# Turn fractions from ScalarE and a product with minus the identity, and output products for all four streams of every tile

**Trace summary.** How to read it: one execution, slowest core, us unless ns; L and a number is a source line. 1 busy time by engine, 2 the same in 40 slices (tenths; PEclk the granted TensorE clock), 3 DMA queues, 4 the chain that set the end, 5 groups by cost and what they waited for, 6 DMA issues and landing times.

```text
span 216.7 us, 2857 instructions; the slowest of 8 cores (210.6 to 216.7 us)
## 1 busy us (share of the span) xinstructions
PE 175.7 (81%) x950; PEld 136.1 (63%) x950; DVE 164.8 (76%) x315; ACT 120.0 (55%) x190; POOL 80.3 (37%) x73
## 2 busy tenths in 40 slices
PE   0289685889889999989999896595399966999892
PEld 0269472746655468887687775474378745888681
DVE  7766539745763988768985399999999999999231
ACT  3712179859236979579879979574245206250031
POOL 8101050000020002764037741807659965776010
PEclk9999999669996999999999999679569997699999
DMA  4802523598700000000000000000000000000000
GB/s 75 217 10 77 143 64 99 129 294 253 254 4 3 0 0 0 3 0 2 0 3 0 0 2 0 2 0 0 0 5 0 0 0 0 3 0 0 0 24 24
DMA packets 11887, 9.14 MB, mean 42 GB/s; under 512 B 1201, under 2 KB 10850, under 8 KB 11874
## 3 DMA queue, kind: packets, MB, share of 16 engines
q1 hardware_dynamic: 9984, 8.27, 13.6%
q10 hardware_dynamic: 1890, 0.70, 1.6%
HBM read 6.35 MB, written 0.26 MB: 31 GB/s over the span
## 4 chain that ended last, share of the span: by engine, by line
PE 52%; DVE 28%; issue 9%; ACT 5%; POOL 4%; DVEq 0%; POOLq 0%; ACTq 0%
PE ring L779 8%; PE pb L834 7%; PE pa L795 5%; DVE smax L1704 4%; PE ring L684 3%; DVE prod L1829 2%; PE pb L697 2%; PE pa L697 2%; POOL gsc L425 2%; PE side L809 2%; PE ring L735 2%; PE side L527 2%; PE side L655 2%; DVE ring L1848 2%; DVE pa L1848 2%
## 5 line engine op out<-in xcount | busy, mean ns | idle before, releaser
L779 PE MATMUL ring<-ht,wgu 128*128 128x256 f32 x128 | 30.6, 384 | 1.4 <-ACT upc L1258 1.0
L779 PEld LDWEIGHTS ring<-ht,wgu 128*128 128x128 f32 x128 | 24.4, 196 | 5.1 <-ACT gsc L1245 1.9
L834 PE MATMUL pb<-prod,wo 128*128 128x256 f32 x80 | 22.4, 428 | 0.3 <-POOL prod L442 0.3
L425 POOL TENSOR_TENSOR gsc<-gsc,rows 128x512 f32<-128x512 f32 x8 | 12.8, 1608 | 18.8 <-ACT gsc L1251 18.7
L834 PEld LDWEIGHTS pb<-prod,wo 128*128 128x128 f32 x80 | 17.0, 217 | 3.9 <-POOL prod L442 0.7
L398 POOL TENSOR_TENSOR rstd<-veps,mhalf 128x2 f32<-128x2 f32 x8 | 6.7, 838 | 31.4 <-DVE veps L1657 20.1
L442 POOL TENSOR_TENSOR prod<-prod,rotors 128x512 f32<-128x512 f32 x12 | 15.5, 1299 | 6.2 <-DVE prod L1842 4.8
L425 POOL TENSOR_TENSOR gsc<-gsc,sc_all 128x512 f32<-128x512 f32 x8 | 10.0, 1273 | 20.8 <-ACT gsc L1251 20.8
L795 PE MATMUL pa<-upc,wdown 128*128 128x256 f32 x64 | 17.7, 417 | 0.0
L434 POOL TENSOR_TENSOR prod<-o_raw,rotors 128x512 f32<-128x512 f32 x12 | 16.6, 1398 | 2.3 <-PE pb L834 1.9
L1245 ACT ACTIVATE gsc<-ring,gub_t 128x256 f32<-128x256 f32 x32 | 13.4, 473 | 4.8 <-PE ring L779 2.5
(11 more groups left out here) (318 smaller groups left out, 436.6 us busy)
## 6 DMA issues: line engine op xcount, KB each, us to landing
wgu<-_L_ffn_gate_up_proj_dram SPq DMA_DIRECT2D x1, 2048.0 KB, 11.7
rows<-qk_part SPq DMA_DIRECT2D x18, 64.0 KB
upc<-in_L_wmod_dram SPq DMA_DIRECT2D x2, 384.0 KB, 6.0
sc_all<-qk_part SPq DMA_DIRECT2D x9, 64.0 KB
sc_all<-qk_part ACTq DMA_DIRECT2D x9, 64.0 KB
wo<-in_L_attn_Wo_dram SPq DMA_DIRECT2D x1, 512.0 KB, 12.9
wk<-in_L_attn_Wk_dram SPq DMA_DIRECT2D x1, 512.0 KB, 6.8
wv<-in_L_attn_Wv_dram SPq DMA_DIRECT2D x1, 512.0 KB, 8.0
```

The lines of the kernel that those rows point to most:

```text
L425: pool.tensor_tensor(gsc[:, n % NG, :], gsc[:, n % NG, :], sca, ALU.mult).then_inc(S["gsc"], 1)
L779: last = mm(ring[:, n % 2, g * 512 + j * L:g * 512 + (j + 1) * L], lhsT=wgu[:, 2 * n + j, g:2 * D:2], rhs=ht[:, b, :], start=True, stop=Tr ...
L834: last = mm(pb[:, 0:L], lhsT=wo[:, (n - 1) // 2, 2 * c + j, :], rhs=prods[(b * CC + c) % 3][:, n - 1, j * L:(j + 1) * L], start=(c == 0 an ...
```

**Old kernel.**

| what | value |
|---|---|
| median of 3 runs | 219.07 us (218.32 to 219.51) |
| profiled execution, its own time | 218.45 us |
| span in the profile, slowest core | 216.7 us |
| TensorE busy | 175.7 us (81%) |
| VectorE busy | 164.8 us (76%) |
| ScalarE busy | 120.0 us (55%) |
| GpSimd busy | 80.3 us (37%) |
| chain that ended last | PE 52%, DVE 28%, issue 9%, ACT 5%, POOL 4% |

**Computes.**

```python
k_real = (x @ Wk).reshape(B, T, H, D)
v = (x @ Wv).reshape(B, T, H, D).astype(complex64)
k = exp(1j * (k_real * 10.0))
rotors = exp(1j * (t[:, None, None] * freqs))[None]
def step(v, binder, probe):
    return real(cumsum(v * binder, axis=1) * probe) / sqrt(1..T)
out_pos = step(v, rotors, conj(rotors))
k_shifted = roll(k, 1, axis=1).at[:, 0].set(0)
out_assoc = step(v, conj(k_shifted), k)
out = out_pos * g_pos + out_assoc * g_assoc
return out.reshape(B, T, HD) @ Wo
```

**Patch.**

`memory_a` and `memory_s` are gone from VectorE. ScalarE subtracts the large constant again (`phase_2`), which leaves the whole turns, and TensorE multiplies these by minus the identity and adds them to the phase that still stands in `pb_k` (`fractions`). Sine and the absolute value are read from PSUM, and the next tile's `phases` waits for that absolute value. The products with `Wo` are made for all four streams of every tile. `minus` is made once from the identity; the output buffer `xo` shares memory with `cent`. The order of the work is new in the lists of all engines; of these lists only TensorE's part from the first tile on is shown.

```diff
-WO_PARTS = (((1, 3), (1, 3), (3, 4, 1, 2), (3, 4, 1, 2)), ((3, 4, 1, 2),) * CC)
+WO_PARTS = ((3, 4, 1, 2),) * (2 * CC)
...
 def phases(b, c):
...
-                    need(pe, "frac", b, c)
+                    need(pe, "fabs", b, c)
...
-                              start=True, stop=True, skip_group_check=True)
+                              start=(j == 0), stop=False, skip_group_check=True)
                 last.then_inc(S["k_ps"], 1)
+
+            def fractions(b, c):
+
+                need(pe, "whole", b, c + 1)
+                for j in range(2):
+                    last = mm(pb_k[:, j * L:(j + 1) * L], lhsT=minus[:, :], rhs=turn[:, j * L:(j + 1) * L],
+                              start=False, stop=True, skip_group_check=True)
+                last.then_inc(S["frac"], 1)
...
+            def phase_2(b, c):
+
+                need(act, "turn", b, c + 1)
+                af(turn[:, :], turn[:, :], ACT.Identity, bias=magic_down[:, 0:1]).then_inc(S["whole"], 1)
...
-                af(sin_t[:, h, :, 1:L + 1], frac[:, h, :].rearrange("p (k t) -> p k t", k=2), ACT.Sin,
-                   scale=-TWO_PI_IN).then_inc(S["sin"], 1)
+                af(sin_t[:, h, :, 1:L + 1], pb_k.rearrange("p (k t) -> p k t", k=2), ACT.Sin,
+                   scale=TWO_PI_IN).then_inc(S["sin"], 1)
...
-                need(act, "sin", b, c + 1)
-                af(frac[:, h, :], frac[:, h, :], ACT.Abs).then_inc(S["fabs"], 1)
+                need(act, "frac", b, c + 1)
+                need(act, "cos", b, c - 1)
+                af(frac[:, h, :], pb_k, ACT.Abs).then_inc(S["fabs"], 1)
...
-            def memory_a(b, c):
-
-                h = c % 2
-                need(dve, "turn", b, c + 1)
-                need(dve, "cos", b, c - 1)
-                stt(out=frac[:, h, :], in0=turn[:, :], scalar=MAGIC, in1=pb_k, op0=ALU.subtract,
-                    op1=ALU.subtract).then_inc(S["frac"], 1)
...
-            def memory_s(b, c, n):
...
-                tt(prods[g][:, n - 1, :], prods[g][:, n - 1, :], prods[g][:, n, :], ALU.add).then_inc(S["sum%d%d" % (n, n + 1)], 1)
```

More of the change, by code:

```diff
@@ L70 @@
 LOCAL = ((False, False, True, True), (True, True, True, True))
-WO_PARTS = (((1, 3), (1, 3), (3, 4, 1, 2), (3, 4, 1, 2)), ((3, 4, 1, 2),) * CC)
-WO_DONE = [sum(len(parts) for parts in (WO_PARTS[0] + WO_PARTS[1])[0:k + 1]) for k in range(2 * CC)]
+WO_PARTS = ((3, 4, 1, 2),) * (2 * CC)
+WO_DONE = [sum(len(parts) for parts in WO_PARTS[0:k + 1]) for k in range(2 * CC)]
 UPS_ON_VECTOR = E // 2 + 4
@@ L85 @@
     mean3=1, cent3=1, sq3=1, var3=1, veps3=1, rstd3=1, rbc3=1, norm3=1, h3=1,
-    k_ps=CC, v2_ps=CC, turn=CC, frac=CC, sin=CC, fabs=CC, cos=CC, val=CC,
+    k_ps=CC, v2_ps=CC, turn=CC, whole=CC, frac=CC, sin=CC, fabs=CC, cos=CC, val=CC,
     in1=CC, in2=CC, in3=CC, in4=CC, cu1=CC, cu2=CC, cu3=CC, cu4=CC,
-    pr1=CC, pr2=CC, pr3=CC, pr4=CC, sum12=CC, sum34=CC, wo=WO_DONE[CC - 1],  yv=1, x3=1,
+    pr1=CC, pr2=CC, pr3=CC, pr4=CC, wo=WO_DONE[CC - 1],  yv=1, x3=1,
     mean4=1, cent4=1, sq4=1, var4=1, veps4=1, rstd4=1, rbc4=1, norm4=1, h4=1,
@@ L124, in build @@
         identb = sb("identb", [P, P], BF16)
+        minus = sb("minus", [P, P])
         mean_w = sb("mean_w", [P, P])
@@ L475, in _ @@
             expert_pair(1, 7)
-            memory_in(0, 2, 2)
[L477 to L483, removed]
+            memory_out(0, 0, 2)
+            memory_out(0, 0, 1)
+            memory_out(0, 1, 1)
+            memory_in(0, 1, 2)
+            deviation(1, "3")
+            memory_in(0, 2, 1)
+            memory_out(0, 1, 2)
+            memory_in(0, 2, 2)
+            memory_out(0, 2, 1)
             memory_in(0, 3, 2)
             memory_in(0, 3, 1)
+            memory_in(1, 0, 2)
             memory_out(0, 2, 2)
-            memory_out(0, 2, 1)
             memory_out(0, 3, 2)
             memory_in(1, 0, 1)
-            memory_in(1, 0, 2)
             memory_out(0, 3, 1)
+            memory_in(1, 1, 2)
+            memory_out(1, 0, 2)
+            memory_in(1, 1, 1)
+            memory_in(1, 2, 2)
             memory_out(1, 0, 1)
-            memory_in(1, 1, 2)
-            memory_in(1, 1, 1)
             deviation(0, "4")
-            memory_out(1, 0, 2)
+            memory_in(1, 2, 1)
+            memory_out(1, 1, 1)
+            memory_in(1, 3, 1)
             memory_out(1, 1, 2)
-            memory_out(1, 1, 1)
-            memory_in(1, 2, 2)
-            memory_in(1, 2, 1)
+            memory_in(1, 3, 2)
             memory_out(1, 2, 1)
-            memory_in(1, 3, 1)
             memory_out(1, 2, 2)
-            memory_in(1, 3, 2)
             memory_out(1, 3, 1)
@@ L830, in memory_wo @@
                     need(pe, "lg", 1, 1)
[L831 to L832 removed]
+                need(pe, "pr%d" % n, b, c + 1)
                 for j in range(2):
                     last = mm(pb[:, 0:L], lhsT=wo[:, (n - 1) // 2, 2 * c + j, :], rhs=prods[(b * CC + c) % 3][:, n - 1, j * L:(j + 1) * L],
[L835 removed]
+                              start=(c == 0 and n == WO_PARTS[0][0] and j == 0), stop=(c == CC - 1 and n == WO_PARTS[0][-1] and j == 1),
                               skip_group_check=True)
@@ L909, in _ @@
             scores_t(0, 1)
+            scores(1, 1)
             scores_t(0, 2)
-            scores(1, 1)
+            scores_t(0, 3)
+            scores(1, 2)
             values(0, 0)
             values(0, 1)
-            scores_t(0, 3)
             scores_t(0, 4)
-            scores(1, 2)
+            scores(1, 3)
             values(0, 2)
@@ L923, in _ @@
             scores_t(0, 7)
-            scores(1, 4)
+            scores(1, 5)
             values(0, 5)
@@ L927, in _ @@
             values(0, 7)
-            scores(1, 5)
+            scores(1, 6)
             turn_values(0)
+            scores(1, 7)
+            attn_out_1(0)
             warm(4, spare)
-            scores(1, 6)
-            attn_out_1(0)
             attn_out_2(0)
-            scores(1, 7)
+            turn_max(1)
             warm(3, low_bank[0])
[L936 to L939, removed]
             scores_t(1, 0)
             scores_t(1, 1)
+            warm(1, low_bank[0])
+            norm_mean(0, "2")
+            scores_t(1, 2)
+            scores_t(1, 3)
+            norm_variance(0, "2")
+            values(1, 0)
+            scores_t(1, 4)
             norm_deviation(0, "2")
-            scores_t(1, 2)
-            values(1, 0)
+            scores_t(1, 5)
             values(1, 1)
-            scores_t(1, 3)
+            values(1, 2)
             router(0)
-            scores_t(1, 4)
-            values(1, 2)
+            scores_t(1, 6)
             values(1, 3)
-            scores_t(1, 5)
-            scores_t(1, 6)
+            scores_t(1, 7)
             values(1, 4)
+            values(1, 5)
             turn_scores(0)
-            scores_t(1, 7)
-            values(1, 5)
             values(1, 6)
+            values(1, 7)
             broadcast(0, 0)
             broadcast(0, 1)
+            turn_values(1)
+            broadcast(0, 2)
             down_bias(0)
-            values(1, 7)
-            broadcast(0, 2)
             broadcast(0, 3)
-            turn_values(1)
+            attn_out_1(1)
             gate_up(0, 0)
-            attn_out_1(1)
             gate_up(0, 1)
+            attn_out_2(1)
             gate_up(0, 2)
-            attn_out_2(1)
             gate_up(0, 3)
-            down_pair(0, 0)
             norm_mean(1, "2")
             gate_up(0, 4)
-            gate_up(0, 5)
+            down_pair(0, 0)
             norm_variance(1, "2")
             down_pair(0, 1)
+            gate_up(0, 5)
             gate_up(0, 6)
             norm_deviation(1, "2")
+            down_pair(0, 2)
             gate_up(0, 7)
             router(1)
-            down_pair(0, 2)
             down_pair(0, 3)
@@ L984, in _ @@
             down_pair(0, 4)
+            gate_up(1, 1)
+            turn_scores(1)
             down_pair(0, 5)
-            turn_scores(1)
             down_pair(0, 6)
@@ L989, in _ @@
             broadcast(1, 0)
-            gate_up(1, 1)
+            gate_up(1, 2)
             broadcast(1, 1)
             norm_mean(0, "3")
-            gate_up(1, 2)
+            gate_up(1, 3)
+            broadcast(1, 2)
             norm_variance(0, "3")
-            gate_up(1, 3)
+            gate_up(1, 4)
             norm_deviation(0, "3")
-            broadcast(1, 2)
-            gate_up(1, 4)
             broadcast(1, 3)
@@ L1001, in _ @@
             down_pair(1, 0)
+            phase_values(0, 0)
             phases(0, 0)
-            phase_values(0, 0)
+            down_pair(1, 1)
+            phase_values(0, 1)
+            fractions(0, 0)
+            gate_up(1, 5)
             phases(0, 1)
-            phase_values(0, 1)
-            down_pair(1, 1)
-            gate_up(1, 5)
+            gate_up(1, 6)
+            fractions(0, 1)
             down_pair(1, 2)
-            gate_up(1, 6)
+            down_pair(1, 3)
             gate_up(1, 7)
```

(224 more changed lines are left out.)

82 lines of the change are left out of this document (36 added, 46 removed).

**After the run.** Faster: a run takes 3.4% less time than it did.

The changed kernel takes 211.69 us in the median, against 219.09 us for the kernel before on the same chip: 7.4 us less, a ratio of 0.9662 with a 95% interval of [0.9618, 0.9706].

What follows compares the result with a forecast made beforehand. The prediction took VectorE to bound the memory block: 5.4 us of fractions and 2.7 us of pair sums leave it, 8.1 us, of which about 4.3 are kept, 219.07 - 4.3 = 214.8 us, between 210.8 and 220.

Steps and rivals of the forecast that it cites:

- VectorE sets the pace of the memory block: Memory block: VectorE is busy 58.56 of 62 us from 120 to 182 us, 9.96 of every 10 from 180 to 200.
- two deductions: Held against VectorE's 8.1 us: the chain's last part is TensorE's, and a phase holds its PSUM half-bank longer; about 4.3 kept.
- TensorE's 48 new records cost 10.4 to 19.4 us against 15.4 us of idle time, and mostly fall into it: TensorE, idle time from 120 to 182 us: 32 fraction and 16 unpaired-product records, 0.216 each at full clock, 0.405 at the lower.
- A TensorE that pauses less keeps the higher clock: TensorE, granted 0.86 from 120 to 182 us: fewer pauses should keep the clock up; 12 records at 184 us save 2.3 us.
- The phase holds its PSUM half-bank longer, which costs: Phase in PSUM: held through a second ScalarE pass and second product until the absolute value is read; no separate size given.
- I keep 4.3 of the 8.1 us: 214.8 us: Whole kernel: of 8.1 us taken from VectorE about 4.3 are gained, 219.07 - 4.3 = 214.8 us.
- The way to a slower kernel, TensorE at the lower clock with 4 us too much work: TensorE's queue: 19.4 us meet 15.4 us idle, grows by 4 us, 223 us; chance of slower by over 0.5%: 0.17.

**Why the prediction was right in direction and range, and where its steps were off.**

The main cause of the 7.4 us is that VectorE lost 8.1 us of work, in an order of the lists that lets it use them and with new work on TensorE that keeps TensorE's clock up. Each of the three was taken away by itself. With 8.6 us of maxima that nobody waits for put on VectorE in the changed kernel the time went back to 218.4 us, a ratio of 1.0017 to the kernel before. With the same work taken from VectorE in the old order, TensorE's list lengthened by 48 records or not, the time stayed: ratios of 0.9973 and 0.9988. With the relief and the new order but without TensorE's products with minus the identity the ratio was 0.9883, about a third of the gain.

- *VectorE sets the pace of the memory block.* Right, for the new order: with the load back it was busy 30.00 of 30 us. As a reason for the gain this step failed. The prediction took a share of 58.56 in 62 us busy to mean that whatever is taken away is gained, less two deductions, and spoke of the new order nowhere. Alone the relief was worth nothing: in the old lists VectorE then waited 3.4 us for GpSimd's first product (1.4 us before) and 1.8 us for TensorE to read a buffer, and 4.9 and 3.7 us where TensorE's list was lengthened as well. An engine at 94% had two others just behind it. That the relief paid rested on the order, which the prediction did not price: so far the sum was lucky.
- *TensorE's 48 new records cost 10.4 to 19.4 us against 15.4 us of idle time, and mostly fall into it.* Right. Its busy time over the span went from 175.7 to 176.5 us.
- *A TensorE that pauses less keeps the higher clock.* Right, and part of the gain. The granted clock from 120 to 182 us rose from 0.86 to 0.97, and the last stretch, from the end of batch element 0's memory block on VectorE to that of element 1's, went from 25.8 us at a mixed clock to 22.9. In the changed kernel without its products with minus the identity that stretch took 24.4 us on core 3, at a clock of 0.93; 32 useless records on TensorE brought it to 22.9 us at 1.00, and the time down by some 0.5% (one execution). They did not bring back the first stretch, between the ends of the two elements' experts: it stayed at 36.1 us, against 33.5 in the changed kernel, where TensorE paused 2.6 instead of 4.7 us for its first output product. And lengthening TensorE's list by 48 records in the kernel before, without the relief, made it 1.2% slower.
- *The Trainium skill on this* (TensorE: Matmul & The Clock Gate, section "What's actually happening"): the array has two clock levels, 1.2 and 2.4 GHz, and activity is what releases the upper one. The trace agrees: 0.216 us a record where the granted clock is 1.00, 0.405 us in the group that began at 184 us before the change, where the window's mean was 0.66 after a stretch with pauses.
- *The phase holds its PSUM half-bank longer, which costs.* It cost next to nothing where the lists are made for it: TensorE waited 0.9 us for ScalarE's second pass. Put into the old order, the same operations made TensorE wait 4.5 us for the absolute value (it had waited 4.3 us there for VectorE's fraction) and 3.1 us more for that pass, VectorE waited for what came late from both, and the kernel took 233.2 to 234.0 against 223.2 us.
- *I keep 4.3 of the 8.1 us: 214.8 us.* The term that was mis-sized: 7.4 us were kept, for 211.69 us. The two deductions, TensorE's chain at the end and the longer hold of the bank, came out at about nothing, with the last stretch at the full clock and hardly a wait for the bank.
- *The way to a slower kernel, TensorE at the lower clock with 4 us too much work*, did not come; the windows from 180 to 200 us show 1.00.

How much of the 7.4 us belongs to the clock and how much to the relief can't be split in full: the relief gave nothing without the order, the order with both operations undone cost 4.8%, more work for TensorE alone cost 1.2%, and relief and order together gave 1.2% without the products with minus the identity and 1.7% with no new work on TensorE at all, on two other chips. The new order of the first 110 us was not tried by itself; on core 3 it came out 1.0 us later.

**What to carry to other kernels.**

An engine that is 94% busy is worth relieving only if the next waits are looked up first: leave the work out of a copy of the kernel, and see which waits come up, before building its replacement. Here work moved to an engine with pauses cost less than its own length, because what stands behind it ran at the higher clock; but only where the lists put it where its input is ready. When an operation gets longer in latency, move the next one back in the list at the same time.

**What the runs showed of the hardware.**

32 records of useless work on TensorE raised its mean granted clock from 0.94 to 0.96 (cores 0 to 5 of the changed kernel without its products with minus the identity) to 0.96 to 0.98 (the execution of 214.75 us with them), and the kernel was not slower for it.

The traces show a granted clock of 0.81 beside the two levels, 0.50 and 1.00, in three of them on two neighbouring cores only. In the kernel without those products cores 6 and 7 stand at 0.81 from about 160 us on, window after window, and take 26.2 us for the last stretch, while cores 4 and 5 of the same die show 1.00 there, apart from some drops to 0.50. A mean clock thus doesn't tell pauses from this level; windows of a few us do.

The kernel before also ran at 223.2 us on one chip and at 218.3 to 219.1 us on the others, with most cores at a clock of 0.88 to 0.92 there and 0.91 to 0.96 on the others: compare kernels on one chip only.
